# One Transformer-like layer on eight cores: the attention normalizer taken in two halves, and the output bias prepared after the attention

## The chip, the cores and the metric

The kernel runs on the 8 cores of one Trainium2 chip. Each core works on one of the 8 sequences of the batch, with its own copy of all weights, and no core talks to another. The metric is the device time in microseconds (us) of the slowest core.

## The reference

For each sequence x (2048 tokens by 1024 features), the reference computes an attention block and a gated feed-forward block, each on a layer norm and each with a residual:

```python
x = x + _L0_attn_ref(_layernorm(x), Wq, Wk, Wv, Wo, bo)   # 16 heads of 64, rope on q and k, causal
#   sim = q @ k.T * 64 ** -0.5; masked to j <= i; attn = softmax(sim); out = (attn @ v) @ Wo + bo
x = x + _L0_ffn_ref(_layernorm(x), W_r, W_k, W_v, mu_r, mu_k)
#   xr, xk = mu * x + (1 - mu) * x_prev (the token before)
#   out = sigmoid(xr @ W_r.T) * (square(relu(xk @ W_k.T)) @ W_v.T)
```

## The kernel before, in words

The program is a list of operations, each put on one engine's in-order queue by `A(engine, function, reads, writes)`. The reads and writes are names of tokens, not addresses. From them a small scheduler sets the semaphore waits: an operation waits for the last writer of each token it reads, and for the last writer and all readers since of each token it writes. The order on each queue is the order of the calls. `pe` is TensorE, `act` ScalarE, `dve` VectorE, `sp` is the DMA queue that POOL issues, and `sync` the one that SyncE issues. A DMA of the `sp` queue waits until all earlier DMAs of that queue have landed, unless both belong to one batch, and whoever waits for a DMA of a batch waits for the whole batch.

The stages on one core are: layer norm and transposes (0 to 90 us in the trace), q and k projections with rope, the attention (about 247 to 657 us), the Wo projection with the residual add, second layer norm and transposes (667 to 757 us), and the feed-forward block.

The attention works on pairs of heads p = 0 to 7, and in each pair on four query blocks of 512, ic = 0 to 3. Such a unit (p, ic) has 4 ic + 4 steps, one for each block J of 128 keys. A step takes scores for both heads (L474, L479; mask added by L485, L488 on the diagonal), one exponential on ScalarE (L491), and four matmuls into a PSUM buffer psO: `pv` (L505) puts the weighted values into partitions 0 to 63 and `pd` (L513), with a matrix of ones, the sums of the exponentials into partitions 64 to 127. Head A has columns 0 to 511 of psO, head B columns 512 to 1023. The A matmuls of a step stand ahead of the B ones. Even ic uses psO0 and odd ic psO1, so that the two buffers alternate. Scores are issued one step ahead.

When a unit is through, its tail follows (`tail_maker`): the reciprocal of the sums into DENl (L523), the multiply for head A into the ao tile (L526), the multiply for head B into aotmp (L531), and a DMA that moves aotmp to partitions 64 to 127 of ao (L534). The tail is issued after the scores of the next unit's second step. A unit's first `pv` needs the tail of the unit that used the same psO before. All of ao is one token, and so a multiply for head A also waits for the aotmp move of the unit before it.

The bias bo is loaded as a row (L565) into bo32, which a memset has cleared (L563), and is split into two bf16 rows boHi (L567) and boLo (L569), which two matmuls with ones add to each tile of the Wo projection (L606, L610). bo32, boHi and boLo lie where the k values of pairs 4 and 5 were. These four steps are issued at the start of pair 7, between the tail of unit (6, 3) and that of unit (7, 0). After the attention come, on the `sp` queue, the load of Wo (L580, into the place of the k values of pairs 0 to 3) and the reload of x as the residual (L586), 14 tiles as one batch and then tiles 4 and 5, which lie over the exponentials' buffers. In the Wo projection (L600) the residual add is L614.

Of the kernel before, what the change touches and what calls it, by code (L numbers as in the profile page):

```python
# [158 lines left out]
def _build_nc(upto=99, taps=()):  # L159
# [7 lines left out]
    bo_t = nc.dram_tensor("bo", [C], F32, kind="ExternalInput")  # L167
# [38 lines left out]
    bo32 = sb("bo32", [128, 1024], F32, 167936)  # L206
    boHi = sb("bohi", [128, 1024], BF16, 172032)
    boLo = sb("bolo", [128, 1024], BF16, 174080)
# [18 lines left out]
    DENl = sb("denl", [128, 1024], F32, 218048)  # L227
# [14 lines left out]
    A = s.add  # L242
# [29 lines left out]
    for cb in range(CC):  # L272
        e, f, rd, wr = wload(WA, 1024 * cb, wq_t, 128 * cb, f"waq{cb}")
        A("sp", f, reads=rd, writes=wr, is_dma=True, name=f"ld_wq{cb}", batch="wq")
    for cb in range(CC):
        e, f, rd, wr = wload(WB, 1024 * cb, wk_t, 128 * cb, f"wbk{cb}")
# [89 lines left out]
    for j in range(TT):  # L366
# [3 lines left out]
          writes=[f"xring{j % 4}"], is_dma=True, name=f"ldx{j}", batch=f"x{j // 2}")  # L370
# [56 lines left out]
    for cb in range(CC):  # L427
        A("sp", (lambda cb=cb: lambda g: g.dma_start(WA[:, 1024 * cb:1024 * (cb + 1)],
                                                     wv_t[128 * cb:128 * (cb + 1), :]))(),
          reads=[], writes=[f"wav{cb}", f"waq{cb}"], is_dma=True, name=f"ld_wv{cb}", batch="wv")  # L430
# [29 lines left out]
    def unit_ctx(p, ic):  # L460
            psO = psO0 if ic % 2 == 0 else psO1
            otokA = "ps4" if ic % 2 == 0 else "ps6"
            otokB = "ps5" if ic % 2 == 0 else "ps7"
            nJ = 4 * ic + 4

            def emit_scores(J, slot):
                i0 = max(512 * ic, 128 * J)
                w = 512 * (ic + 1) - i0
                sreg = psA if J % 2 == 0 else psB
                stokA = "ps0" if J % 2 == 0 else "ps2"  # L470
                stokB = "ps1" if J % 2 == 0 else "ps3"
                es, etok = Er[slot], f"E{slot}"
                diag = J >= 4 * ic
                A("pe", (lambda p=p, J=J, i0=i0, w=w, sreg=sreg, diag=diag: lambda t: t.matmul(  # L474
                    sreg[:, 0:w], D_kt[0:64, 2048 * p + 128 * J:2048 * p + 128 * J + 128],
                    C_qt[0:64, 2048 * p + i0:2048 * p + i0 + w], start=True, stop=not diag,
                    tile_position=(0, 0)))(),
                  reads=[f"kt_p{p}", f"qt_p{p}"], writes=[stokA, f"qt_r{p}", f"kt_r{p}"], name=f"sA{p}_{ic}_{J}")
                A("pe", (lambda p=p, J=J, i0=i0, w=w, sreg=sreg, diag=diag: lambda t: t.matmul(  # L479
                    sreg[:, 512:512 + w], D_kt[64:128, 2048 * p + 128 * J:2048 * p + 128 * J + 128],  # L480
                    C_qt[64:128, 2048 * p + i0:2048 * p + i0 + w], start=True, stop=not diag,
                    tile_position=(64, 0)))(),
                  reads=[f"kt_p{p}", f"qt_p{p}"], writes=[stokB, f"qt_r{p}", f"kt_r{p}"], name=f"sB{p}_{ic}_{J}")
                if diag:
                    A("pe", (lambda sreg=sreg: lambda t: t.matmul(  # L485
                        sreg[:, 0:128], idb[:, :], mnegb[:, :], start=False, stop=True))(),
                      reads=["idb", "mnegb"], writes=[stokA], name=f"mA{p}_{ic}_{J}")
                    A("pe", (lambda sreg=sreg: lambda t: t.matmul(  # L488
                        sreg[:, 512:640], idb[:, :], mnegb[:, :], start=False, stop=True))(),
                      reads=["idb", "mnegb"], writes=[stokB], name=f"mB{p}_{ic}_{J}")  # L490
                A("act", (lambda sreg=sreg, es=es, w=w: lambda sc: sc.activation(  # L491
                    es[:, :].rearrange("p (a b) -> p a b", a=2)[:, :, 0:w],
                    sreg[:, :].rearrange("p (a b) -> p a b", a=2)[:, :, 0:w],
                    AF.Exp, scale=0.125))(),
                  reads=[stokA, stokB], writes=[etok, stokA, stokB], name=f"ex{p}_{ic}_{J}")

            def emit_pv(J, slot):
                i0 = max(512 * ic, 128 * J)
                w = 512 * (ic + 1) - i0
                rel = i0 - 512 * ic  # L500
                es, etok = Er[slot], f"E{slot}"
                for hb, otok, ecol, ocol in ((0, otokA, 0, 0), (1, otokB, 512, 512)):
                    h = 2 * p + hb
                    A("pe", (lambda J=J, h=h, w=w, rel=rel, es=es, ecol=ecol, ocol=ocol, psO=psO, nJ=nJ:
                             lambda t: t.matmul(  # L505
                        psO[0:64, ocol + rel:ocol + rel + w],
                        E_v[:, 1024 * J + 64 * h:1024 * J + 64 * h + 64],
                        es[:, ecol:ecol + w],
                        start=(J == 0), stop=(J == nJ - 1), tile_position=(0, 0),
                        skip_group_check=True))(),  # L510
                      reads=[etok, f"vsb{J}"], writes=[otok], name=f"pv{p}_{ic}_{J}_{hb}")
                    A("pe", (lambda J=J, w=w, rel=rel, es=es, ecol=ecol, ocol=ocol, psO=psO, nJ=nJ:
                             lambda t: t.matmul(  # L513
                        psO[64:128, ocol + rel:ocol + rel + w],
                        ones128[:, 0:64],
                        es[:, ecol:ecol + w],
                        start=(J == 0), stop=(J == nJ - 1), tile_position=(0, 64),
                        skip_group_check=True))(),
                      reads=[etok, "ones"], writes=[otok], name=f"pd{p}_{ic}_{J}_{hb}")


            def tail_maker(p=p, ic=ic, psO=psO, otokA=otokA, otokB=otokB):
                A("dve", (lambda psO=psO: lambda v: v.reciprocal(  # L523
                    DENl[64:128, :], psO[64:128, :]))(),
                  reads=[otokA, otokB], writes=["denl"], name=f"rcp{p}_{ic}")
                A("dve", (lambda p=p, ic=ic, psO=psO: lambda v: v.tensor_mul(  # L526
                    B_ao[0:64, 2048 * p + 512 * ic:2048 * p + 512 * ic + 512],
                    psO[0:64, 0:512], DENl[64:128, 0:512]))(),
                  reads=[otokA, "denl", "h1t"], writes=["ao"], name=f"nmA{p}_{ic}")
                at_sl = slice(512 * (ic % 2), 512 * (ic % 2) + 512)  # L530
                A("dve", (lambda p=p, ic=ic, psO=psO, at_sl=at_sl: lambda v: v.tensor_mul(  # L531
                    aotmp[0:64, at_sl], psO[0:64, 512:1024], DENl[64:128, 512:1024]))(),
                  reads=[otokB, "denl"], writes=[f"aot{ic % 2}", otokB], name=f"nmB{p}_{ic}")
                A("sync", (lambda p=p, ic=ic, at_sl=at_sl: lambda sy: sy.dma_start(  # L534
                    B_ao[64:128, 2048 * p + 512 * ic:2048 * p + 512 * ic + 512],
                    aotmp[0:64, at_sl]))(),
                  reads=[f"aot{ic % 2}"], writes=["ao"], is_dma=True, name=f"amv{p}_{ic}")
            return emit_scores, emit_pv, tail_maker
# [16 lines left out]
    for i, (p, ic, J) in enumerate(steps):  # L555
        if i + 1 < len(steps):
            do_scores(i + 1)
        if (p, ic) != prev_unit:
            if unit_tail[0] is not None:
                unit_tail[0](); unit_tail[0] = None  # L560
            prev_unit = (p, ic)
            if p == 7 and ic == 0:
                A("dve", lambda v: v.memset(bo32[0:64, :], 0.0),  # L563
                  reads=["kt_r4", "kt_r5"], writes=["bo32"], name="bo_z")
                A("sp", lambda g: g.dma_start(bo32[0:1, :], bo_t.ap()),  # L565
                  reads=["bo32"], writes=["bo32"], is_dma=True, name="bo_ld")
                A("dve", lambda v: v.tensor_copy(boHi[0:64, :], bo32[0:64, :]),  # L567
                  reads=["bo32"], writes=["bohi"], name="bo_hi")
                A("dve", lambda v: v.tensor_sub(boLo[0:64, :], bo32[0:64, :], boHi[0:64, :]),  # L569
                  reads=["bo32", "bohi"], writes=["bolo"], name="bo_lo")  # L570
        emitters[(p, ic)][1](J, i % 3)
        if J == 4 * ic + 3:
            unit_tail[0] = emitters[(p, ic)][2]
# [5 lines left out]
    for cb in range(CC):  # L579
        A("sp", (lambda cb=cb: lambda g: g.dma_start(Wo_sb[:, 1024 * cb:1024 * (cb + 1)],  # L580
                                                     wo_t[128 * cb:128 * (cb + 1), :]))(),
          reads=["kt_r0", "kt_r1", "kt_r2", "kt_r3"],
          writes=[f"wo{cb}"], is_dma=True, name=f"ld_wo{cb}", batch="wo")

    for j in list(range(0, 4)) + list(range(6, 16)) + [4, 5]:
        A("sp", (lambda j=j: lambda g: g.dma_start(Ax[:, 1024 * j:1024 * (j + 1)],  # L586
                                                   x_t[128 * j:128 * (j + 1), :]))(),
          reads=[], writes=[f"xt{j}"] + x_deps[j], is_dma=True, name=f"ldx2_{j}",
          batch="xr2" if j not in (4, 5) else None)


    tt_order = [15, 14, 13, 12, 11, 10, 9, 8, 7, 6, 5, 4, 0, 3, 2, 1]
    pend2 = []
# [265 lines left out]
```

How the kernel before makes its waits and increments, by code:

```python
            def body(eng):  # L129
                for op in per_eng[eng_name]:
                    for pkey in sorted(op.resolved_waits):
                        val = op.resolved_waits[pkey]
                        if marks.get((eng_name, pkey), 0) >= val:
                            continue
                        marks[(eng_name, pkey)] = val
                        eng.wait_ge(sems[pkey], val)
                    ins = op.fn(eng)
                    if op.is_dma:
                        ins.then_inc(sems[self.semkey(op)], 16)
                    elif op.inc_needed:
                        ins.then_inc(sems[self.semkey(op)], 1)
# [663 lines left out]
        def syb(sy):  # L805
            bodies["sync"](sy)
            for k in sorted(qtot):
                sy.wait_ge(sems[k], qtot[k])
```

## Time and profile before

| | us |
|---|---|
| two timed runs | 976.04, 992.12 |
| their median | 984.08 |
| the profiled execution's own time | 973.93 |
| its span, first to last instruction, slowest core (core 4) | 972.4 |
| spans of the eight cores | 960.6 to 972.4 |

TensorE is busy for 754.7 us of the span (78%), VectorE for 579.3 (60%), ScalarE for 436.2 (45%). The 32 reciprocals of L523 are the costliest group of instructions with 209.9 us. A busy share says how much an engine did, not who waited for it; for that one has to look at the waits and the timeline.

### The profile page before, as it was taken

The page shows a single profiled execution, that of the slowest core. Times are in us where ns is not written, and L with a number is a line of the kernel's source. Part 1 is how long each engine was busy: PE and PEld are TensorE (multiplying, and loading weights), DVE is VectorE, ACT ScalarE, POOL GpSimd, SP SyncE. Part 2 cuts the span into 40 slices and gives each one's busy share as a digit, 9 for nine tenths or more (in the row PEclk, how much of TensorE's full clock was granted, in tenths as well). Part 3 has the DMA queues.
Part 4 walks back from the last instruction along what each step waited for, and adds up shares of the span by engine and source line. Part 5 has one row for each costly group of instructions (what it writes and reads, how often), then busy time and mean ns, then how long its engine had stood idle before and what let it go on. Part 6 is the DMA issues. An engine that isn't in the chain of part 4 may idle for free.

```text
span 972.4 us, 12909 instructions; the slowest of 8 cores (960.6 to 972.4 us)
## 1 busy us (share of the span) xinstructions
PE 754.7 (78%) x4246; PEld 299.8 (31%) x4288; DVE 579.3 (60%) x740; ACT 436.2 (45%) x580; POOL 42.9 (4%) x83
## 2 busy tenths in 40 slices
PE   0115999979998787878787878685999399497998
PEld 0113444433333222222222222121333144143443
DVE  3454442563554848484848575834788888055587
ACT  3444331321246676767676767480444233122200
POOL 3100001000000000000000000130000100101000
PEclk9999999999999898989899989795999699798999
DMA  7961337320000000000000000581000400400533
GB/s 174 188 166 38 76 77 130 87 65 2 3 4 3 7 6 7 5 9 4 9 4 9 4 9 4 92 297 58 1 1 1 87 1 0 87 1 10 121 152 152
DMA packets 21121, 52.30 MB, mean 54 GB/s; under 512 B 3360, under 2 KB 5408, under 8 KB 21056
## 3 DMA queue, kind: packets, MB, share of 16 engines
q0 software_dynamic: 10816, 24.20, 12.4%
q1 hardware_dynamic: 8704, 23.07, 7.7%
q10 hardware_dynamic: 1536, 4.20, 1.9%
q8 instruction: 36, 0.59, 0.3%
q14 instruction: 29, 0.24, 0.1%
HBM read 47.26 MB, written 8.39 MB: 57 GB/s over the span
## 4 chain that ended last, share of the span: by engine, by line
PE 57%; DVE 13%; ACT 13%; DMA 9%; issue 5%; POOL 0%; DVEq 0%; ACTq 0%; SPq 0%; POOLq 0%
ACT er L491 11%; PE psO L505 11%; DVE denl L523 6%; DMA xri<-x 5%; PE psA L474 5%; PE psO L402 4%; DMA swp<-qraw 3%; PE psO L768 3%; PE psO L697 3%; PE psB L600 3%; PE psA L352 3%; PE psB L352 2%; PE psA L402 2%; PE psA L600 2%; PE psO L723 2%
## 5 line engine op out<-in xcount | busy, mean ns | idle before, releaser
L523 DVE RECIPROCAL denl<-psO 64x1024 f32<-64x1024 f32 x32 | 209.9, 6561 | 120.5 <-PE psO L513 120.2
L505 PE MATMUL psO<-er,vsb 128*64 128x512 bf16 (+3 forms) x640 | 184.3, 368 | 78.8 <-ACT er L491 48.1
L491 ACT ACTIVATE er<-psA 128x1024 bf16<-128x1024 f32 (+1 forms) x160 | 150.2, 939 | 137.3 <-PE psA L479 94.7
L513 PE MATMUL psO<-er,ones 128*64 128x512 bf16 (+3 forms) x640 | 189.9, 378 | 0.0
L491 ACT ACTIVATE er<-psB 128x1024 bf16<-128x1024 f32 (+2 forms) x160 | 136.0, 850 | 13.7 <-PE psB L488 8.4
L505 PEld LDWEIGHTS psO<-er,vsb 128*64 128x64 bf16 x640 | 47.9, 109 | 150.1 <-issue 143.1
L320 PE MATMUL psO<-idb,hs 128*128 128x128 bf16 x128 | 16.2, 306 | 73.1 <-ACT hs L305 70.7
L474 PE MATMUL psA<-qt,kt 64*128 64x512 bf16 (+1 forms) x160 | 61.6, 385 | 0.0
L479 PE MATMUL psA<-qt,kt 64*128 64x512 bf16 (+1 forms) x160 | 61.6, 385 | 0.0
L418 DVE TENSOR_TENSOR swp<-swp,sinb 128x2048 bf16<-128x2048 bf16 x16 | 19.6, 1226 | 67.7 <-DMA swp<-qraw 59.5
L479 PE MATMUL psB<-qt,kt 64*128 64x512 bf16 (+2 forms) x160 | 56.9, 355 | 0.3
L474 PE MATMUL psB<-qt,kt 64*128 64x512 bf16 (+2 forms) x160 | 56.9, 356 | 0.0
L513 PEld LDWEIGHTS psO<-er,ones 128*64 128x64 bf16 x640 | 47.2, 110 | 0.0
L739 DVE TENSOR_TENSOR ka<-ka 128x512 bf16<-128x512 bf16 x32 | 13.6, 425 | 50.8 <-ACT ka L735 50.7
L600 PE MATMUL psA<-wosb,ao 128*128 128x512 bf16 x120 | 32.0, 411 | 11.2 <-DMA ao<-aotmp 10.7
L282 DVE TENSOR_REDUCE stats<-xri 128x1 f32<-128x1024 f32 x16 | 19.4, 1213 | 28.3 <-DMA xri<-x 28.3
L410 ACT CAST qraw<-psO 128x512 bf16<-128x512 f32 x32 | 18.8, 586 | 38.9 <-PE psO L402 17.3
L352 PE MATMUL psA<-wa,h1t 128*128 128x512 bf16 x124 | 30.3, 398 | 7.6 <-DVE vsb L359 6.9
L286 ACT ACTIVATE vsb<-ax 128x1024 bf16<-128x1024 f32 x16 | 16.9, 1057 | 42.7 <-DVE ax L614 42.7
L320 PEld LDWEIGHTS psO<-idb,hs 128*128 128x128 bf16 x128 | 12.4, 138 | 76.6 <-issue 76.6
L723 PE MATMUL psA<-xkr,wktsb 128*128 128x512 bf16 x63 | 18.6, 458 | 20.8 <-DMA wktsb<-wkt 14.4
L474 PEld LDWEIGHTS psA<-qt,kt 64*128 64x128 bf16 x160 | 14.9, 93 | 60.8 <-issue 60.8
(129 smaller groups left out, 1189.6 us busy)
## 6 DMA issues: line engine op xcount, KB each, us to landing
xri<-x SPq DMA_DIRECT2D x16, 512.0 KB, 6.6
ax<-x POOLq DMA_DIRECT2D x16, 512.0 KB, 11.1
out<-ax SPq DMA_DIRECT2D x16, 512.0 KB, 2.7
swp<-qraw ACTq DMA_DIRECT2D x24, 128.0 KB, 2.3
swp<-qraw SPq DMA_DIRECT2D x24, 128.0 KB, 2.5
wa<-wq POOLq DMA_DIRECT2D x8, 256.0 KB, 13.8
wb<-wk POOLq DMA_DIRECT2D x8, 256.0 KB, 13.7
wa<-wv POOLq DMA_DIRECT2D x8, 256.0 KB, 10.5
```

The costliest lines, as they stand in the source:

```text
L352: return t.matmul(ps[:, o:o + 512], B_h1t[:, 2048 * cb + 128 * tt:2048 * cb + 128 * tt + 128], WA[:, 1024 * cb + 512 * half:1024 * cb + 51 ...
L402: return t.matmul(ps[:, o:o + 512], Wsb[:, 1024 * cb + 128 * co:1024 * cb + 128 * co + 128], B_h1t[:, 2048 * cb + 512 * tch:2048 * cb + 51 ...
L474: A("pe", (lambda p=p, J=J, i0=i0, w=w, sreg=sreg, diag=diag: lambda t: t.matmul(sreg[:, 0:w], D_kt[0:64, 2048 * p + 128 * J:2048 * p + 12 ...
L479: A("pe", (lambda p=p, J=J, i0=i0, w=w, sreg=sreg, diag=diag: lambda t: t.matmul(sreg[:, 512:512 + w], D_kt[64:128, 2048 * p + 128 * J:204 ...
L491: A("act", (lambda sreg=sreg, es=es, w=w: lambda sc: sc.activation(es[:, :].rearrange("p (a b) -> p a b", a=2)[:, :, 0:w], sreg[:, :].rear ...
L505: lambda t: t.matmul(psO[0:64, ocol + rel:ocol + rel + w], E_v[:, 1024 * J + 64 * h:1024 * J + 64 * h + 64], es[:, ecol:ecol + w], start=( ...
L513: lambda t: t.matmul(psO[64:128, ocol + rel:ocol + rel + w], ones128[:, 0:64], es[:, ecol:ecol + w], start=(J == 0), stop=(J == nJ - 1), t ...
L523: A("dve", (lambda psO=psO: lambda v: v.reciprocal(DENl[64:128, :], psO[64:128, :]))(), reads=[otokA, otokB], writes=["denl"], name=f"rcp{ ...
L600: A("pe", (lambda tt=tt, half=half, cb=cb, slot=slot: lambda t: t.matmul(slot[0][:, slot[1]:slot[1] + 512], B_ao[:, 2048 * cb + 128 * tt:2 ...
L697: A("pe", (lambda tt=tt, half=half, cb=cb, slot=slot: lambda t: t.matmul(slot[0][:, slot[1]:slot[1] + 512], B_xr[:, 2048 * cb + 128 * tt:2 ...
L723: A("pe", (lambda dk=dk, tch=tch, cb=cb, slot=slot: lambda t: t.matmul(slot[0][:, slot[1]:slot[1] + 512], WkT_sb[:, 1024 * cb + 128 * dk:1 ...
L768: A("pe", (lambda tt=tt, half=half, dk=dk, slot=slot: lambda t: t.matmul(slot[0][:, slot[1]:slot[1] + 512], B_ka[:, 2048 * dk + 128 * tt:2 ...
```

## The change

The reciprocal of a tail is taken in two halves: columns 0 to 511 (head A), then the multiply for head A, then columns 512 to 1023 (head B), then the multiply for head B. The first half reads only head A's token. The multiply for head A now also writes head A's token. And the four bias steps are issued after the whole attention, behind the Wo load and the reload of x.

```diff
             def tail_maker(p=p, ic=ic, psO=psO, otokA=otokA, otokB=otokB):
                 A("dve", (lambda psO=psO: lambda v: v.reciprocal(
-                    DENl[64:128, :], psO[64:128, :]))(),
-                  reads=[otokA, otokB], writes=["denl"], name=f"rcp{p}_{ic}")
+                    DENl[64:128, 0:512], psO[64:128, 0:512]))(),
+                  reads=[otokA], writes=["denl"], name=f"rcpA{p}_{ic}")
                 A("dve", (lambda p=p, ic=ic, psO=psO: lambda v: v.tensor_mul(
                     B_ao[0:64, 2048 * p + 512 * ic:2048 * p + 512 * ic + 512],
                     psO[0:64, 0:512], DENl[64:128, 0:512]))(),
-                  reads=[otokA, "denl", "h1t"], writes=["ao"], name=f"nmA{p}_{ic}")
+                  reads=[otokA, "denl", "h1t"], writes=["ao", otokA], name=f"nmA{p}_{ic}")
                 at_sl = slice(512 * (ic % 2), 512 * (ic % 2) + 512)
+                A("dve", (lambda psO=psO: lambda v: v.reciprocal(
+                    DENl[64:128, 512:1024], psO[64:128, 512:1024]))(),
+                  reads=[otokB], writes=["denl"], name=f"rcpB{p}_{ic}")
...
             prev_unit = (p, ic)
-            if p == 7 and ic == 0:
-                A("dve", lambda v: v.memset(bo32[0:64, :], 0.0),
-                  reads=["kt_r4", "kt_r5"], writes=["bo32"], name="bo_z")
-                A("sp", lambda g: g.dma_start(bo32[0:1, :], bo_t.ap()),
-                  reads=["bo32"], writes=["bo32"], is_dma=True, name="bo_ld")
-                A("dve", lambda v: v.tensor_copy(boHi[0:64, :], bo32[0:64, :]),
-                  reads=["bo32"], writes=["bohi"], name="bo_hi")
-                A("dve", lambda v: v.tensor_sub(boLo[0:64, :], bo32[0:64, :], boHi[0:64, :]),
-                  reads=["bo32", "bohi"], writes=["bolo"], name="bo_lo")
...
+    A("dve", lambda v: v.memset(bo32[0:64, :], 0.0), reads=["kt_r4", "kt_r5"], writes=["bo32"], name="bo_z")
+    A("sp", lambda g: g.dma_start(bo32[0:1, :], bo_t.ap()),
+      reads=["bo32"], writes=["bo32"], is_dma=True, name="bo_ld")
+    A("dve", lambda v: v.tensor_copy(boHi[0:64, :], bo32[0:64, :]),
+      reads=["bo32"], writes=["bohi"], name="bo_hi")
+    A("dve", lambda v: v.tensor_sub(boLo[0:64, :], bo32[0:64, :], boHi[0:64, :]),
+      reads=["bo32", "bohi"], writes=["bolo"], name="bo_lo")
```

On VectorE, around the start of pair 7, the kernel before has the tail of unit (6, 3), the bias steps (bo is bo32), and the tail of unit (7, 0):

```order
L523 RECIPROCAL denl<-psO 64x1024 [waits s_dve,s_pe]
L526 TENSOR_TENSOR ao<-psO,denl 64x512 [waits s_dve,s_syncq]
L531 TENSOR_TENSOR aotmp<-psO,denl 64x512
L563 MEMSET bo_65 64x1024
L567 CAST bohi<-bo_65 64x1024 [waits s_spq]
L569 TENSOR_TENSOR bolo<-bo_65,bohi 64x1024 [waits s_dve]
L523 RECIPROCAL denl<-psO 64x1024 [waits s_pe]
```

With the change, VectorE has at the end of the attention the tail of unit (7, 3), the bias steps, and the first residual adds of the Wo projection:

```order
L523 RECIPROCAL denl_90<-psO1 64x512 [waits s_dve,s_pe]
L526 TENSOR_TENSOR ao_56<-psO1,denl_90 64x512 [waits s_dve,s_syncq]
L531 RECIPROCAL denl_90<-psO1 64x512 [waits s_dve,s_pe]
L534 TENSOR_TENSOR aotmp_92<-psO1,denl_90 64x512 [waits s_dve]
L585 MEMSET bo32_65 64x1024
L588 CAST bohi_66<-bo32_65 64x1024 [waits s_spq]
L590 TENSOR_TENSOR bolo_67<-bo32_65,bohi_66 64x1024 [waits s_dve]
L615 TENSOR_TENSOR ax_54<-ax_54,psA 128x512 [waits s_pe]
```

The bias steps have gone from between two tails of the attention to behind the last one, and each tail has one more instruction and two more waits.

On POOL's DMA queue, from the load of wv to that of W_r:

```order
 L428 DMA wa<-wv 128x1024 x8
-L565 DMA bo_65<-bo 1x16x64
-L580 DMA wosb<-wo 128x1024 x8
-L586 DMA ax<-x 128x1024 x16
-L649 DMA wrtsb<-wrt 128x1024 x8
-L712 DMA wktsb<-wkt 128x1024 x8
-L757 DMA wvtsb<-wvt 128x1024 x8
-L796 UNCONDITIONAL_BRANCH
+L574 DMA wosb<-wo 128x1024 x8
+L580 DMA ax<-x 128x1024 x16
+L586 DMA bo_65<-bo 1x16x64
+L650 DMA wrtsb<-wrt 128x1024 x8
```

The bias load has moved from ahead of the Wo load to behind the reload of x; the Wo load now follows the wv load, and what it waits for by itself is the last scores of pairs 0 to 3.

## Rows read from the trace of the kernel before

**Rows 1.** Waits of TensorE, 246 to 657 us: total, times, longest (us).
```profile
PE psO L505 <- DVE ao L526: 29.7, 8, 5.9
```

**Rows 2.** Timeline at a pair boundary: start us, us, instruction [idle <-releaser].
```profile
362.53 6.56 DVE L523 RECIPROCAL denl<-psO 64x1024 f32<-64x1024 f32 x1 [9.49 <-PE psO L513]
...
369.26 0.68 DVE L526 TENSOR_TENSOR ao<-psO,denl 64x512 bf16<-64x512 f32 x1 [0.17 <-DVE denl L523]
369.87 0.67 DVE L531 TENSOR_TENSOR aotmp<-psO,denl 64x512 bf16<-64x512 f32 x1
370.09 0.61 PE L505 MATMUL psO<-er,vsb 128*64 128x512 bf16 x1 [3.39 <-DVE ao L526]
...
370.69 0.60 PE L505 MATMUL psO<-er,vsb 128*64 128x512 bf16 x1
```

**Rows 3.** Timeline of TensorE at a later boundary.
```profile
514.45 0.38 PE L505 MATMUL psO<-er,vsb 128*64 128x512 bf16 x1 [3.40 <-DVE ao L526]
...
515.05 0.38 PE L505 MATMUL psO<-er,vsb 128*64 128x512 bf16 x1 [0.19 <-DVE aotmp L531]
```

**Rows 4.** Timeline of VectorE: reciprocals of units (3,3), (4,3), (6,3), (7,3).
```profile
458.97 6.56 DVE L523 RECIPROCAL denl<-psO 64x1024 f32<-64x1024 f32 x1 [10.14 <-PE psO L513]
...
506.89 6.56 DVE L523 RECIPROCAL denl<-psO 64x1024 f32<-64x1024 f32 x1 [9.86 <-PE psO L513]
...
602.73 6.56 DVE L523 RECIPROCAL denl<-psO 64x1024 f32<-64x1024 f32 x1 [10.14 <-PE psO L513]
...
656.99 6.56 DVE L523 RECIPROCAL denl<-psO 64x1024 f32<-64x1024 f32 x1 [9.56 <-PE psO L513]
```

**Rows 5.** Timeline, 610 to 626 us: VectorE and TensorE.
```profile
610.90 0.91 DVE L563 MEMSET bo<- 64x1024 f32 x1 [0.16 <-issue]
615.80 0.69 DVE L567 CAST bohi<-bo 64x1024 bf16<-64x1024 f32 x1 [3.99 <-DMA bo<-bo]
616.59 1.22 DVE L569 TENSOR_TENSOR bolo<-bo,bohi 64x1024 bf16<-64x1024 f32 x1
617.84 6.56 DVE L523 RECIPROCAL denl<-psO 64x1024 f32<-64x1024 f32 x1
...
625.40 0.61 PE L505 MATMUL psO<-er,vsb 128*64 128x512 bf16 x1 [5.93 <-DVE ao L526]
```

**Rows 6.** Timeline of VectorE: a reciprocal of one column.
```profile
679.46 0.16 DVE L295 RECIPROCAL stats<-stats 128x1 f32<-128x1 f32 x1
```

**Rows 7.** Timeline of TensorE: first psO matmul of unit (5, 2).
```profile
524.48 0.38 PE L505 MATMUL psO<-er,vsb 128*64 128x512 bf16 x1 [0.85 <-ACT er L491]
```

**Rows 8.** Timeline of POOL, 600 to 670 us.
```profile
612.47 0.51 POOL L565 DMA_DIRECT2D bo<-bo  x1 [463.06 <-PE psO L513]
616.25 4.26 POOL L580 DMA_DIRECT2D wosb<-wo  x8 [3.27 <-DMA bo<-bo]
634.14 7.30 POOL L586 DMA_DIRECT2D ax<-x  x14 [13.63 <-DMA wosb<-wo]
658.87 0.53 POOL L586 DMA_DIRECT2D ax<-x  x1 [17.42 <-DMA ax<-x]
662.94 0.53 POOL L586 DMA_DIRECT2D ax<-x  x1 [3.54 <-DMA ax<-x]
```

**Rows 9.** Line L534, 620 to 630 us: the aotmp move during the Wo load.
```profile
DMA to landing us min/median/max: 6.0/6.0/6.0
```

**Rows 10.** Chain that ended last: start us, us, what (the last aotmp move).
```profile
665.14 1.90 DMA ao<-aotmp
```

**Rows 11.** Timeline of TensorE at the start of the Wo projection.
```profile
667.56 3.19 PE L600 MATMUL psA<-wosb,ao 128*128 128x512 bf16 x7 [10.69 <-DMA ao<-aotmp]
...
671.08 0.63 PE L610 MATMUL psA<-bolo,ones 1*128 1x512 bf16 x1
```

**Rows 12.** DMA issues: tile, queue, count, KB each, median us to landing.
```profile
mukb<-muk POOLq DMA_DIRECT2D x1, 4.0 KB, 10.4
```

**Rows 13.** Windows: busy us (instructions) by engine; then clock, DMA share, GB/s.
```profile
370.00:373.00 3.00, 2.91 (x12) 0.72 (x12) 2.83 (x2) 1.00 (x1) 0.00 (x0) 0.50 0.10 22
```

## The prediction

> **What bounds the kernel now.** I read first, of the waits inside the attention stage (247 to 657 us), the ones that TensorE spends at the psO matmuls: eight waits for the multiply that follows a reciprocal, 29.7 us together, the longest 5.9 [rows 1]. Everything the change touches is on that path or at its end. The timeline of one pair boundary shows a wait from inside [rows 2]. Call T the start of the reciprocal of a pair's last unit, (p-1, 3). At T = 362.53 it starts and lasts 6.56; the first multiply starts at T+6.73 and takes 0.68, the second starts at T+7.34 and ends at T+8.01. TensorE finished the short unit (p, 0) meanwhile, wants the same psO buffer for unit (p, 1), and idles 3.39 us until T+7.56. Its second pair of matmuls, into the other half of psO, starts at T+8.16, and this number matters most below. Here it might be thought to be only 0.6 us of matmul behind the first. But at another boundary the clock was still high, the first pair took 0.38, and the second again started at 515.05, T+8.16 with T = 506.89, with a wait of its own of 0.19 for the second multiply [rows 3, 4]. So the release of the second half sets the end of the wait, and the first matters only because it comes a matmul earlier. Seven of the eight waits are of this kind, one for each of pairs 1 to 7 (29.7 less 5.9 is 3.4 each).
>
> The eighth is the 5.93 us one. It is not at a boundary: VectorE's queue ran the bias steps between two tails, memset 610.90, then four us of nothing until the bias row had landed, two casts, and only at 617.84 the reciprocal of unit (7, 0), whose buffer unit (7, 2) waits for until 625.40 [rows 5]. Spacing of the T reciprocals says what it costs in all: 54.26 for the last one, 47.92 for the first shown and 95.84 for the two between, 47.92 each [rows 4].
>
> **Part 1, the split reciprocal.** A reciprocal of one column takes 0.16 [rows 6], one of 1024 columns 6.56, so a column costs 6.26 ns and a half 3.36; the two halves cost 0.16 more than the whole. In the new order each step waits for the one before on VectorE: a wait like that costs 0.17 [rows 2], and the second half now waits for the first multiply because both use denl. From T: 3.36 + 0.17 + 0.68, so the first half of psO is free at T+4.21 (before: T+7.41); + 0.17 + 3.36 + 0.17 + 0.67 = T+8.58 for the second half (before: T+8.01). The first half can start a little before T, as it waits only for its own matmuls, whose other pair is 0.6 at 512 columns and so some 0.1 at the last step's 128; I take +0.5 in place of 0.57. TensorE can do the first pair early, at about T+4.4, then stands at the second pair until T+8.66, since its queue is in order: 0.5 later than now. Seven boundaries: **+3.5**. Below, if the fixed cost or one wait overlaps: 7 x 0.3 = 2.1; above, if one more wait of 0.17 comes in: 7 x 0.7 = 4.9. Gain from the early release: none, because what it allows is 0.2 to 0.4 us of matmul that then is done and waits.
>
> The Trainium skill, page Perfetto Trace Analysis, section Optimizing Scalar/DVE Operations, gives some 125 ns per VectorE instruction on PSUM as fixed access cost. By that price the split adds 0.13 instead of 0.16 at each boundary, so 0.2 us less in all; no run here separates the two.
>
> Next, what gets late behind that. The tail of unit (p, 0) queues behind the tail of (p-1, 3) on VectorE and so ends 8.5 + 0.17 + 8.5 = T+17.2; its buffer is wanted by unit (p, 2), whose first matmul starts 17.59 after T [rows 4, 7], the second pair some 0.2 later (a pair is out of the way in 0.2 to 0.4 at the high clock), and both 0.5 later after the change: T+18.3. Slack 0.9, so no wait there: zero, but thin. The tails of pair 0 have more room and the other units have over 10 us.
>
> **Part 2, the bias steps leave the last pair.** After the change VectorE goes at T+8.67 straight to the tail of (7, 0). The last pair then runs like the others: 54.26 less 47.92. I take **-6.3**, and 0.4 to either side for what the clock does at a boundary (case (d) below).
>
> **Part 3, POOL's queue.** The bias load stood ahead of the Wo load, which starts at 616.25 when it has landed, and that ahead of the residual reload [rows 8]. Gone from there, Wo waits only for the last scores of pair 3, just ahead of T = 458.97 [rows 4]. Wo then loads from about 458.5 to 476.4 (634.14 - 616.25 = 17.9), x from 476 to 501 (24.7 as now). The ends matter to nobody; cover is plenty. But in the Wo load now, the small transfer of an aotmp half took 6.0 us to land and not 1.9 [rows 9, 10]. The one of (3, 3) is issued at T+8.6 and would land at T+14.6; the first multiply of (4, 0) waits for it (both write ao) and is due at T+12.2. So it starts 2.6 late, its unit's tail ends at T+19.8, and (4, 2), due at T+18.3, waits 1.6: **+1.5**. If the transfer lands in under 4 us it is zero; if reload traffic also catches the next, 2.5.
>
> **Part 4, the start of the Wo projection.** Now the last T is 656.99, the last transfer lands 1.90 after 665.14 [rows 10], the Wo matmuls start at 667.56 and the second bias matmul at 671.08, T+14.1 [rows 11]. The tail costs +0.5 here as well: due T+14.6. The moved steps, with the durations that they have now [rows 5, 8]: second multiply ends T+8.5, memset T+8.67 to 9.58, load issued 0.66 later at T+10.24, first cast 3.33 after that at T+13.57, second one starts 0.79 later and takes 1.22: T+15.6, and with 0.15 for the semaphore the matmul starts at T+15.7. So a wait of 1.1. The load itself queues behind the reload of tiles 4 and 5, which need the last exponentials free: two transfers 4.07 apart [rows 8]. They no longer wait for the rest of the reload (which ended at 658.87), so the second is down by about T+8, earlier than the T+10.24 at which the bias load is ready to go. Wo start: 0.5 + 1.1 = **+1.6**, between 0.5 (casts hidden) and 4.
>
> **Sum.** +3.5 - 6.3 + 1.5 + 1.6 = +0.3 us. Against the profiled execution's own 973.93 this is 974.2. The two timed runs are 976.04 and 992.12, their median 984.08; the lower one agrees with the profiled execution, the upper has 16 us that I can't place in this trace. I predict 975.5, between 974.2 and 976.3.
>
> **Rivals.**
> (a) The early release works as it reads: the second half isn't what TensorE stands at. Then seven waits end at T+4.4 and not T+7.56, 3.2 each, -22, and with -6.3 and +1.6 about 947, faster by 2.8%. For it: TensorE's recorded wait names the first multiply. Against: 0.19 of wait for the second, and the same T+8.16 at both clock rates [rows 2, 3]. Beside it, the same section of the Trainium skill says that breaking up VectorE instructions may help where they cause bubbles on other engines while VectorE isn't saturated, which would be this case; the rows show both halves wanted at once. Chance 0.03.
> (b) The bias chain at the Wo start is long. Every microsecond that the bias row takes to land beyond 2.2 goes to the end, as TensorE stands at its bias matmul and VectorE's residual adds are behind the casts. It now takes 3.2; a row just as small took 10.4 in the busy first stage [rows 12]. At 10.4: +7.2, or 981.5, slower by 0.8%. Against: the DMA queues are nearly empty then. Chance 0.10.
> (c) The last pair gains nothing, because the tail of (7, 0) is late for another reason (transfers, the thin slack): 974.2 + 6.3 = 980.5. Chance 0.07.
> (d) The clock. After a boundary's wait TensorE runs at half rate for a while: 0.50 granted in 370 to 373, matmuls 0.61 and not 0.38 [rows 2, 13]. With 0.23 more for each pair of matmuls over the few steps until the rate is back, part of it under ScalarE's work, I put such a stretch at half a microsecond. The early matmul pair splits the idle time in two; that could spare the drop or lengthen it, 7 x 0.5 = 3.5 either way: 971 or 978. Chance 0.15.
>
> The forecast itself has 0.65. The range takes in the bounds of the four terms (-4 to +6), cases (b) to (d), and most of the way to the higher of the two timed runs: 969 to 988. A measurement of this kernel can tell about 2%, 19 us, from no change; only (a) is outside. Faster 0.03, same 0.94, slower 0.03 (for several bad ends of the terms together).
>
> **What the profile after should show.** Right: 64 reciprocals of 512 columns at 3.36; at boundaries a psO matmul pair near T+4.4, then a wait of about 4 us for the second multiply; spacing of T 48.5 in pairs 1 to 7, the last one too; Wo load near 458; a wait of 1 us at the second bias matmul. Wrong: the second pair starts before T+8, the last pair stays above 50, a transfer of aotmp in the loads' time stops more than one unit, or the bias matmuls wait several microseconds.

## The result, and the profile after

The changed kernel is slower by a little: 978.75 us, the median of 28 runs, against 974.76 of 27 runs of the kernel before; the ratio is 1.0035, interval [1.0023, 1.0046], or 3.4 us. (The ratio leaves out executions of either kernel that took some 20 to 60 us longer, and the 992.12 of the two timed runs was one of those; the two medians hold them.) The sum in the forecast had +0.3, and 3.4 is clear of it. The kernel before, run again among the experiments, gave 1.0002 [0.9992, 1.0013].

TensorE's waits in the attention of the changed kernel, on its slowest core (core 3, span 973.9), 246 to 670 us: total, times, longest.

```profile
PE psO L505 <- ACT er L491: 53.1, 117, 1.1
PE psO L505 <- DVE aotmp L534: 22.9, 8, 3.5
```

In place of 29.7 us for the multiply of head A [rows 1], TensorE now waits 22.9 for that of head B. The sum went down, and still nothing was won. The timeline of one pair boundary shows why (T = 412.24; the stretch of [rows 2], one boundary later):

```profile
412.24 3.36 DVE L523 RECIPROCAL denl<-psO 64x512 f32<-64x512 f32 x1 [9.34 <-PE psO L513]
...
415.77 0.68 DVE L526 TENSOR_TENSOR ao<-psO,denl 64x512 bf16<-64x512 f32 x1 [0.17 <-DVE denl L523]
...
416.63 3.36 DVE L531 RECIPROCAL denl<-psO 64x512 f32<-64x512 f32 x1 [0.17 <-PE psB L479]
...
417.32 0.38 PE L505 MATMUL psO<-er,vsb 128*64 128x512 bf16 x1 [0.85 <-ACT er L491]
...
420.09 0.68 DVE L534 TENSOR_TENSOR aotmp<-psO,denl 64x512 bf16<-64x512 f32 x1
...
420.92 0.60 PE L505 MATMUL psO<-er,vsb 128*64 128x512 bf16 x1 [3.19 <-DVE aotmp L534]
```

The first pair of matmuls no longer waits for VectorE and starts at T+5.1. The second, which began at T+8.16 in the kernel before [rows 2, 3], begins at T+8.68. What TensorE needs to go on is later by 0.52. The wait itself did not get longer: it is 3.19 where it was 3.39, but it now has another idle time of 0.85 ahead of it, with a matmul pair of 0.38 between.

Windows across this boundary (busy us by engine; then granted clock, DMA share, GB/s):

```profile
417.00:420.00 3.00, 0.41 (x2) 0.14 (x2) 2.99 (x1) 0.99 (x2) 0.00 (x0) 0.72 0.00 0
420.00:423.00 3.00, 2.08 (x8) 0.45 (x8) 2.74 (x2) 0.78 (x1) 0.00 (x0) 0.50 0.10 22
423.00:426.00 3.00, 3.00 (x18) 0.76 (x16) 2.65 (x3) 1.78 (x3) 0.00 (x0) 0.64 0.02 5
```

2 x (1 - clock) x 3.00 gives the time at half rate, that is at 1.2 and not 2.4 GHz: 1.7 + 3.0 + 2.2 = 6.8 us for this wait. On core 7 of the kernel before, at the same boundary, it is half of that, 3.4:

```profile
414.00:417.00 3.00, 1.97 (x10) 0.56 (x10) 2.82 (x3) 0.32 (x1) 0.00 (x0) 0.76 0.09 22
417.00:420.00 3.00, 3.00 (x18) 0.64 (x14) 3.00 (x1) 2.01 (x3) 0.00 (x0) 0.67 0.00 0
```

POOL's queue, after [rows 8]:

```profile
460.06 4.24 POOL L574 DMA_DIRECT2D wosb<-wo  x8 [312.21 <-PE psO L513]
477.83 7.33 POOL L580 DMA_DIRECT2D ax<-x  x14 [13.54 <-DMA wosb<-wo]
...
659.96 0.53 POOL L580 DMA_DIRECT2D ax<-x  x1 [3.83 <-DMA ax<-x]
665.78 0.51 POOL L586 DMA_DIRECT2D bo<-bo  x1 [5.29 <-DVE bo L585]
```

The loads moved under pair 4, and VectorE there waits for the delayed moves (tails of units (4, 0) and (4, 1); the third line is from the list of waits, 450 to 510 us, and counts unit (4, 2) too):

```profile
475.99 0.68 DVE L526 TENSOR_TENSOR ao<-psO,denl 64x512 bf16<-64x512 f32 x1 [2.62 <-DMA ao<-aotmp]
...
488.32 0.68 DVE L526 TENSOR_TENSOR ao<-psO,denl 64x512 bf16<-64x512 f32 x1 [3.80 <-DMA ao<-aotmp]
```

```profile
DVE ao L526 <- DMA ao<-aotmp: 9.8, 3, 3.8
```

In both profiles of the changed kernel these three multiplies wait on every core, 1.4 to 6.1 us each.

The start of the Wo projection: the bias is ready before it is wanted, so nothing waits [rows 5, 11].

```profile
668.57 1.22 DVE L590 TENSOR_TENSOR bolo<-bo,bohi 64x1024 bf16<-64x1024 f32 x1
```

```profile
670.14 0.63 PE L611 MATMUL psA<-bolo,ones 1*128 1x512 bf16 x1
```

One core is too little for a difference of 3 us. The next table has the mean of all eight cores in every profile (two each of the kernel before and the changed one; the profiles come from several chips). Spacing of pair p is the time between the starts of the first reciprocals of units (p-1, 3) and (p, 3). "To Wo" runs from the last of them to the first Wo matmul, "Wo" from there to the issue of the W_r load. "Half" is the half-rate time, worked out from windows as above: at the seven boundaries together (T+4 to T+24 each), and in the first 20 us of Wo. Where the bias steps are still in pair 7 (before, split only), the last of these windows takes in part of their stall too: 8.5 to 9.0 us at half rate on each core in place of 3.4 or 6.8, so the attention columns of those kernels are not of boundaries alone.

| kernel | pairs 1, 2, 3 | 4 | 5, 6 | 7 | sum | to Wo | Wo | half, att. | half, Wo |
|---|---|---|---|---|---|---|---|---|---|
| before | 47.8 47.9 48.1 | 47.7 | 47.7 47.9 | 52.95 | 340.1 | 10.7 | 86.4 | 35.7 | 7.1 |
| before, again | 47.9 47.9 48.1 | 47.7 | 47.8 47.9 | 52.9 | 340.2 | 10.3 | 85.6 | 36.9 | 5.4 |
| changed | 48.8 48.5 48.6 | 50.0 | 48.6 48.6 | 47.9 | 341.0 | 10.8 | 86.8 | 43.0 | 7.5 |
| changed, again | 48.7 48.5 48.5 | 50.8 | 48.5 48.7 | 48.0 | 341.6 | 10.8 | 87.1 | 42.5 | 8.0 |
| split only | 48.8 48.5 48.6 | 49.3 | 48.6 48.7 | 54.5 | 347.0 | 10.8 | 86.7 | 48.2 | 7.8 |
| move only | 47.7 47.8 48.0 | 47.6 | 47.7 47.9 | 47.35 | 334.1 | 10.3 | 88.6 | 27.3 | 11.4 |
| bias at (6,3) | 47.8 47.9 48.1 | 47.7 | 47.7 48.0 | 47.4 | 334.5 | 10.3 | 88.2 | 29.4 | 11.0 |
| changed, fill | 47.1 47.1 47.4 | 50.2 | 47.2 47.4 | 46.8 | 333.3 | 10.8 | 86.5 | 3.1 | 6.9 |
| bias (6,3), Wo fill | 47.7 47.8 48.0 | 47.7 | 47.7 48.0 | 47.35 | 334.3 | 10.2 | 83.05 | 28.2 | 0 |
| denl tokens | 48.6 48.4 48.3 | 50.8 | 48.3 48.4 | 48.2 | 340.9 | 10.7 | 85.5 | 41.6 | 6.5 |
| ao token | 48.8 48.5 48.6 | 48.3 | 48.9 48.9 | 48.5 | 340.4 | 10.8 | 86.8 | 43.5 | 7.1 |
| ao token, fill | 47.5 47.1 47.4 | 47.2 | 47.1 47.4 | 47.2 | 331.0 | 10.8 | 85.3 | 0 | 4.0 |
| bias (6,3), both fills | 46.7 46.7 47.0 | 46.7 | 46.7 47.0 | 46.4 | 327.0 | 10.2 | 83.1 | 0 | 0 |

### The profile page after: what moved, and what is told of

It is laid out like the page before. It is cut to its first block, busy times and chain, and to the rows that moved or that the text cites. A ratio compares the mean times of both kernels' runs of the same rounds, so it can differ in the third digit from the quotient of the medians.

```text
span 973.9 us, 13082 instructions; the slowest of 8 cores (966.7 to 973.9 us)
## 1 busy us (share of the span) xinstructions
PE 758.5 (78%) x4288; PEld 300.5 (31%) x4288; DVE 587.0 (60%) x772; ACT 436.4 (45%) x580; POOL 42.9 (4%) x83
## 4 chain that ended last, share of the span: by engine, by line
PE 62%; ACT 14%; DVE 10%; DMA 8%; issue 5%; POOL 0%; DVEq 0%; ACTq 0%; SPq 0%; POOLq 0%
ACT er L491 12%; PE psO L505 11%; DMA xri<-x 5%; PE psA L474 5%; PE psO L402 5%; DVE denl L531 3%; PE psA L402 3%; PE psA L352 3%; PE psO L769 3%; PE psO L698 3%; PE psB L402 3%; PE psB L601 3%; PE psB L352 2%; PE psA L601 2%; PE psO L724 2%
## 5 line engine op out<-in xcount | busy, mean ns | idle before, releaser
L523 DVE RECIPROCAL denl<-psO 64x512 f32<-64x512 f32 x32 | 107.5, 3360 | 101.3 <-PE psO L513 99.3
L531 DVE RECIPROCAL denl<-psO 64x512 f32<-64x512 f32 x32 | 107.5, 3360 | 5.5 <-PE psA L479 1.6
L505 PEld LDWEIGHTS psO<-er,vsb 128*64 128x64 bf16 x640 | 47.9, 109 | 149.1 <-issue 142.6
L513 PEld LDWEIGHTS psO<-er,ones 128*64 128x64 bf16 x640 | 47.1, 110 | 0.0
L601 PE MATMUL psA<-wosb,ao 128*128 128x512 bf16 x128 | 33.7, 411 | 10.8 <-DMA ao<-aotmp 10.8
L352 PE MATMUL psA<-wa,h1t 128*128 128x512 bf16 x128 | 33.1, 418 | 8.0 <-DVE vsb L359 8.0
```

The lines of the kernel that those rows point to most:

```text
L352: return t.matmul(ps[:, o:o + 512], B_h1t[:, 2048 * cb + 128 * tt:2048 * cb + 128 * tt + 128], WA[:, 1024 * cb + 512 * half:1024 * cb + 51 ...
L505: lambda t: t.matmul(psO[0:64, ocol + rel:ocol + rel + w], E_v[:, 1024 * J + 64 * h:1024 * J + 64 * h + 64], es[:, ecol:ecol + w], start=( ...
L513: lambda t: t.matmul(psO[64:128, ocol + rel:ocol + rel + w], ones128[:, 0:64], es[:, ecol:ecol + w], start=(J == 0), stop=(J == nJ - 1), t ...
L523: A("dve", (lambda psO=psO: lambda v: v.reciprocal(DENl[64:128, 0:512], psO[64:128, 0:512]))(), reads=[otokA], writes=["denl"], name=f"rcp ...
L531: A("dve", (lambda psO=psO: lambda v: v.reciprocal(DENl[64:128, 512:1024], psO[64:128, 512:1024]))(), reads=[otokB], writes=["denl"], name ...
L601: A("pe", (lambda tt=tt, half=half, cb=cb, slot=slot: lambda t: t.matmul(slot[0][:, slot[1]:slot[1] + 512], B_ao[:, 2048 * cb + 128 * tt:2 ...
```

## Experiments

Ratios are against the kernel before, run on the same chip.

### The split alone

```diff
# the kernel before with the new tail_maker; the bias steps stay at the start of pair 7
```

> Only the tails are changed (halved reciprocals), the bias steps stay at the start of pair 7. Theory S (the split lengthens every pair by what the tail of its predecessor gets longer): 0.6 us for each of seven pairs, 1.1 in place of 0.6 in pair 7, where two longer tails follow each other with the bias steps between, and 0.5 at the start of the Wo projection: +5 us, ratio 1.005, and in the profile pair spacings of some 48.5 (last one 53.9). Rival U (the split is free, and the changed kernel is slower for its moved loads and its bias steps at the start of Wo): ratio 1.000, spacings as before, 47.8.

Measured: 1.0082 [1.0068, 1.0096], 8 us slower. The rival falls, and the sum that I had for the split (+5) was too small: it is 6.8 us in the attention alone, of which 1.6 in pair 7 and 1.6 in pair 4, where no load runs beside it. On core 0 the multiply of head B of unit (3, 3), at the start of pair 4, came 0.46 after its reciprocal and not 0.17; that is 0.3 of the 1.6 of pair 4, and the rest is open.

### The move alone

```diff
# the changed kernel with the tail_maker of before
```

> Only the four bias steps are moved behind the attention, the tails stay whole. Theory S: the last pair 52.95 to 47.9 on the mean core (-5), no collision in pair 4 (the multiply of head A is due 14.9 after the reference reciprocal and the aotmp move lands by 14.3), +1.0 at the second bias matmul: -4 us, ratio 0.996. Rival U: the moved loads and bias steps cost what the last pair gains and 3 us more: ratio 1.003.

Measured: 0.9975 [0.9964, 0.9986], 2.4 us faster, so the rival falls here too. Pair 7 gives 5.6 us, and pair 4 shows no collision. But Wo takes 88.6 and not 86: 2.6 us are given back there, nearly half of the gain, with TensorE's wait before Wo no longer than it was. The half-rate time after the idle start of Wo is 11.4 us and not 7.1 or 5.4.

### The bias steps where VectorE is idle

```diff
-            if p == 7 and ic == 0:
+            if p == 6 and ic == 3:
```

> The kernel before with the four bias steps issued at the start of unit (6, 3) and so behind the tail of (6, 2), where VectorE is idle for nine microseconds, in place of the start of pair 7. Theory S: the last pair falls to 47.9 and nothing appears at the start of Wo: -5 us, ratio 0.995. Rival U says the same of this one but 5 to 8 us between it and the kernel with only the move; theory S says 1.

Measured: 0.9970 [0.9956, 0.9984], less than the 0.995 that I expected. As good as the move, no better: the stall is gone (47.4), and Wo is long again (88.2).

### The changed kernel again

> The changed kernel again. Ratio 1.0035 as on record. What it is for is the profile: between the first Wo matmul and the end the first profile of the changed kernel is 2.2 us longer than that of the kernel before on the mean core (305.1 against 302.9), though from the second bias matmul on the two programs are the same. Theory N (scatter from one execution to the next): the surplus moves by a microsecond or two in this profile and in the others of this call, with no order by kernel. Theory Q (something that the change leaves behind, the clock above all): +2 again here and not for the kernel with only the move.

Measured: 1.0027 [1.0013, 1.0041]. Pair 4 came out at 49.3 to 53.0 on the eight cores; the other spacings repeat within 0.3. The stages behind Wo scatter from core to core by three to seven microseconds in every kernel, most where the W_k load is waited for (14.6 and 18.3 us on two cores of the kernel before, run again), with no order by kernel that I can see.

### The kernel before again

> The kernel before again, for a second profile of its eight cores. Theory N (the Wo phase's 84.8, 87 or 89 us is drawn anew in each execution): its mean moves by a microsecond from 86.4 and all three lengths occur. Theory Q (it hangs on when the attention ended against the clock's last rise, so on the kernel): 84.8 again on about half of the cores, which no core had in the two kernels with the bias steps moved.

Measured: 1.0002. The Wo phase comes in steps: 84.5 to 85, about 87, or 88.5 to 89 us, with 3 to 4, 8 to 9 or 12 to 13 us at half rate. The shortest occurs on 10 of 16 core records of the kernel before, on 2 of 16 of the changed kernel and on none of 16 with the stall of pair 7 removed and whole reciprocals. This speaks for the half of theory Q that says that it hangs on the kernel. That it is the time at which the attention ends is not shown, and by what rule it goes is not settled.

### TensorE kept busy at the boundaries

```diff
+        if p > 0 and ic == 1 and J == 0:
+            for _f in range(12):
+                A("pe", lambda t: t.matmul(psA[:, 0:512], ones128[:, :], C_qt[:, 0:512],
+                                           start=True, stop=True),
+                  reads=["ones", "qt_p0"], writes=["ps0"], name=f"fill{p}_{_f}")
         emitters[(p, ic)][1](J, i % 3)
```

> The changed kernel, with twelve added 128x512 matmuls into psA just before the first value matmul of unit (p, 1), p = 1 to 7, so that TensorE works through most of the boundary's wait; nobody reads their result. Half-rate time at a boundary in the profiles so far is 3.4 or 6.8 us on a core, 4.6 on average in the kernel before (pairs 0 to 6) and 6.2 in the changed one. Theory C (the longer wait costs twice: 0.5 directly, and as much again because it lets the half-rate stretch grow): without the drop the spacing of the pairs falls from 48.6 to 47.9 or below, half-rate time in the attention from 43 us to a few, and the kernel is 4 us faster than the changed one, ratio near 0.999. Rival D (the surplus of the split is all on VectorE, 0.7 to 0.8 a boundary, and the clock has no part in it): spacing stays at 48.5, ratio 1.003.

Measured: 0.9971 [0.9955, 0.9987], 6 us faster than the changed kernel, and theory C holds in the main: the clock has a part. (The kernel gained more than the 0.999 that I expected.) TensorE on core 0 at the boundary with T = 408.27:

```profile
413.28 2.75 PE L567 MATMUL psA<-qt,ones 128*128 128x512 bf16 x12 [0.74 <-ACT er L491]
415.96 0.40 PE L505 MATMUL psO<-er,vsb 128*64 128x512 bf16 x1
...
416.95 0.38 PE L505 MATMUL psO<-er,vsb 128*64 128x512 bf16 x1 [0.58 <-DVE aotmp L534]
```

The second pair still starts at T+8.68, but what follows runs at 0.38 and not 0.60. The clock's window:

```profile
415.00:418.00 3.00, 2.42 (x15) 0.78 (x13) 2.72 (x3) 0.19 (x1) 0.00 (x0) 1.00 0.00 0
```

The spacing falls by 1.1 to 1.6 us a pair (pair 4 aside). The first pair of matmuls starts at T+7.7 here and not at T+5.1, and it costs nothing: the early release of the first half is worth nothing. Pair 4 is still long, 47.5 to 51.9, and six of the eight cores have 3.4 to 6.8 us at half rate in it, all behind the boundary.

### TensorE kept busy before Wo

```diff
+    for _f in range(40):
+        A("pe", lambda t: t.matmul(psA[:, 0:512], ones128[:, :], C_qt[:, 0:512],
+                                   start=True, stop=True),
+          reads=["ones", "qt_p0"], writes=["ps0"], name=f"fillw_{_f}")
```

> The kernel before with the bias steps at the start of unit (6, 3), and forty added matmuls into psA between the last value matmul and the Wo projection; nobody reads their result. Removing the stall of the last pair took 5.5 us out of the attention and only 3 out of the kernel; the Wo phase took 88.2 us on the mean core in place of 86.4, with 11 us at half rate in place of 7. Theory C (that phase's length is set by how long the half rate lasts after its idle start): it falls to 83 us on all cores, -5 us against the same kernel without the matmuls, ratio 0.992. Rival D (the phase's length has another cause, such as the reload or VectorE): it stays between 85 and 89, ratio 0.997.

Measured: 0.9923 [0.9907, 0.9940]. Wo takes 83.0 to 83.1 on all cores. Timeline of TensorE, core 1:

```profile
648.50 8.81 PE L578 MATMUL psA<-qt,ones 128*128 128x512 bf16 x40
658.86 1.89 PE L605 MATMUL psA<-wosb,ao 128*128 128x512 bf16 x8 [1.55 <-DMA ao<-aotmp]
```

Eight Wo matmuls take 1.89 where seven took 3.19 [rows 11]. All of the phase's excess over 83 was the clock.

### A token for each half of denl

```diff
-                  reads=[otokA], writes=["denl"], name=f"rcpA{p}_{ic}")
+                  reads=[otokA], writes=["denlA"], name=f"rcpA{p}_{ic}")
...
-                  reads=[otokA, "denl", "h1t"], writes=["ao", otokA], name=f"nmA{p}_{ic}")
+                  reads=[otokA, "denlA", "h1t"], writes=["ao", otokA], name=f"nmA{p}_{ic}")
```

> The changed kernel with a token of its own for each half of denl, so that the second half of the reciprocal no longer waits for the first multiply to be complete. Tail: 0.24 shorter (an instruction behind another without a wait starts 0.07 before the end of that, with one 0.17 after), so seven boundaries 1.7 us. If theory C holds as well and the wait at a boundary is near the length that decides between 3.4 and 6.8 us at half rate, up to 2 us more: ratio 1.000 to 1.002. Rival E (fixed cost of the second instruction alone, not the waits): no change, 1.003.

Measured: 1.0045 [1.0022, 1.0067], too wide to separate from the changed kernel's 1.0035, and above the 1.000 to 1.002 that I expected. In the profile the second pair of matmuls starts at T+8.54 on all cores, 0.14 earlier and not 0.24, and pairs 1 and 2 are 0.1 to 0.2 shorter where the half-rate time is the same (48.43 against 48.52 in pair 2). So the wait that I removed is 0.14 of the 0.52; rival E falls as well.

### A token for the multiply of head A

```diff
-                  reads=[otokA, "denl", "h1t"], writes=["ao", otokA], name=f"nmA{p}_{ic}")
+                  reads=[otokA, "denl", "h1t"], writes=["aoA", otokA], name=f"nmA{p}_{ic}")
...
-                  reads=["ao", f"wo{cb}"], ...
+                  reads=["ao", "aoA", f"wo{cb}"], ...
```

> The changed kernel with a token of its own for what the multiply of head A writes, which the Wo projection reads as well as the old one; so a multiply no longer waits for the aotmp move of the unit before. Theory S (Wo load and reload, now under pair 4, delay these moves, and the moves the multiplies): pair 4 falls from 50.0 and 50.8 in the two profiles to 49.3, what it has with the split alone, and all cores have the same there; ratio 1.002. Rival F (pair 4 is long for another reason, the loads slow TensorE or ScalarE themselves): pair 4 stays at 50 to 51 with the same spread, 1.0035.

Measured: 1.0011 [1.0000, 1.0022], and pair 4 is down to 48.0 to 49.0. Theory S holds for pair 4: it is 1.7 to 2.5 us shorter than in the two profiles of the changed kernel. It is also 1.0 below the 49.3 that I expected, as six cores have only 3.4 us at half rate there. The pairs together are just 0.6 to 1.2 us shorter, since pairs 5 to 7, now at 6.8 us at half rate on all cores, take 0.2 to 0.6 more each.

> The same with the twelve matmuls at each boundary, so that the clock stays up and pair 4 can be read without it: it was 47.5 to 51.9 on the eight cores with the matmuls and the old token, against 47.1 in the pairs around it. Theory S: 47.1 to 47.5 on all cores, 3 us off on the mean core and ratio 0.994. Rival F: 50 as before, 0.997.

Measured: 0.9893 [0.9876, 0.9909]. Pair 4 is 47.14 on seven cores and 47.33 on one, with the loads still beside it. So they slow no engine, and the collision was the token: 50.2 - 47.2 = 3.0 us on the mean core, the half rate that the late multiplies brought in pair 4 with it. On the two cores where the clock did not fall in pair 4 it is 0.35 and 1.15. The kernel gained more than the 0.994 that I expected; the pairs account for 2.3 us on the mean core, and the rest is open.

### The version that beats both

> Whole reciprocals, bias steps at the start of unit (6, 3), the twelve matmuls at each boundary and the forty before the Wo projection: the version that the runs point to. Against the changed kernel with the twelve matmuls its pair spacing tells what the split costs when the clock has no part. Theory S: 0.5 less, 46.6 in place of 47.1, the Wo phase 83.0; kernel about 13 us faster than before, ratio 0.987. Rival G (with TensorE kept busy the split's early first half does pay, as the waits are longer than the added work): spacing 47.1 or more.

Measured: 0.9822 [0.9802, 0.9842], 17 us faster than the kernel before, where I expected 13. Against the split with the same fill, the spacing is 46.67 and not 47.14. The split's own price is 0.47 a boundary; rival G falls.

## Why the prediction was wrong, step by step

**What set the end of the wait: right.** The second half of psO decides; the first is released early for nothing. It was shown three ways: T+8.16 became T+8.68 where +0.5 was forecast, the added matmuls delayed the first pair and the second still started at T+8.68, and whole reciprocals are 0.47 a boundary better when the clock is held. Rival (a) is out. The first pair came at T+5.1 and not T+4.4, and the wait behind it is 3.2 and not 4, which changes nothing in the sum. The rule of the Trainium skill beside it (Perfetto Trace Analysis, Optimizing Scalar/DVE Operations), that breaking up VectorE instructions may help where they cause bubbles, goes the other way here, since TensorE asks for both parts within one matmul pair. The fixed cost of the second reciprocal is 2 x 3.360 - 6.561 = 0.16 us, as taken.

**Part 1, +3.5: too small, and this is the step that failed.** Five boundaries away from pairs 4 and 7 cost 3.4 together, 0.7 each. The VectorE part was right with 0.5. The rest is the clock, which I had as case (d), at half a microsecond either way and a chance of 0.15, and as a thing apart from the sum, where it counts for nothing. It is a term of the sum. With the clock held by the added matmuls these five pairs take 46.79 on average with whole reciprocals and 47.25 with halves, 0.46 more. Without them it is 47.90 and 48.59: the clock costs 1.11 a boundary before and 1.34 after, the other 0.23. The half-rate time of a wait comes in two sizes. In the kernel before, 28 of 80 records (five boundaries, eight cores, two profiles) have 6.8 us and 52 have 3.4; in the changed kernel 64 have 6.8. The mean rose from 4.6 to 6.1 us. Where the kernel before shows both, the larger one costs 0.3 to 0.7 more, by pair (pair 1: 47.5 and 48.25; pair 5: 47.7 and 47.9). Why the changed boundary draws the larger one more often is open: its last wait is the shorter one (3.19 against 3.39), but the stretch with little work around it is longer.

**Part 2, -6.3: right mechanism, too large.** It was read on core 4, the slowest one, whose last pair took 54.26; only two of the eight cores are like that, the others have 52.4 to 52.9. Without the stall pair 7 takes 47.4: 5.6 us on the mean core. With the split's own price in it, 52.9 became 47.9, -5.0.

**Part 3, +1.5: right mechanism, too small.** Pair 4 rose by 2.7, and by about 2.0 beyond the 0.7 that each pair pays. The multiply of (4, 0) began 2.6 late on the slowest core, as forecast. But I had one tail held (2.5 us if a second is), and gave more than one as a sign of being wrong: all cores have three. With the boundaries' clock held the collision is 3.0 on the mean core, and between 0.35 and 4.7 on single cores; the larger ones have 3.4 to 6.8 us at half rate behind it. The move's time to land under the loads varies as well, 5.9 to 7.1 us on the slowest core.

**Part 4, +1.6: wrong in what it named.** The bias row landed faster than I had it: its first cast started 2.0 us after the issue and not 3.3, and the second was ready 0.3 before its matmul. The start costs 0.3. In its place came 0.9 in the Wo phase, again from the clock, which the sum had at nothing here too: the short version of the phase has become rare.

**The sum.** Mean of two profiles each: pairs +1.1, to Wo +0.3, Wo +0.9, before the first of these reciprocals +0.4, behind Wo +0.7 (of spans of 966.5 and 969.9), together the 3.4 that the runs show. The last two are within what cores scatter by, and I can't lay them to the change. Of the 3.1 between this and the +0.3 of the forecast, the clock makes up the most: an estimate of 2.5, from 0.23 at each of seven boundaries and 0.9 in Wo. The reading of one core in Part 2 is 0.7, the further tails of Part 3 are 0.5, and the scatter of the last two is 1.1; the start of Wo, 0.3 and not 1.6, takes 1.3 off. The forecast's 975.5 was also pulled up towards the 992.12 of the two timed runs; against the median of 974.76 it stands for +0.7. Where the two parts are run alone, they give +8.0 and -2.4; that they don't add to 3.4 is for one part pair 7, where the split costs 1.6 with the stall and 0.6 without it.

**Why Wo starts at half rate for 4, 9 or 13 us** stays open: it goes with the kernel, perhaps with when its attention ends, but no run varied that alone.

## What to carry to other kernels

When a wait is for two halves, ask which one the waiting engine takes last, and how soon it asks for it after the first: splitting the producer helps only if there is work for the time between. A wait of TensorE has two prices, its length and the half-rate stretch behind it; both belong in the sum, and a gain upstream can be given back by the second. Read stalls on all cores, not on the slowest, and look at what an earlier transfer's traffic does to small moves that share one dependency name.

## What the runs showed of the hardware

TensorE's granted clock was 0.50 for 3.4 or for 6.8 us around the boundaries' waits of 3.1 to 3.4 us, hardly anything between, and around the wait of 10.3 to 12.0 us before Wo half rate lasted 3 to 4, 8 to 9 or 12 to 13 us into the work. Twelve matmuls that nobody reads, 2.75 us, kept it at 1.00 through every boundary, and forty kept it so before Wo. The Trainium skill (TensorE: Matmul & The Clock Gate, HAM oscillation) says that a kernel with a long idle gap in each round pays the throttle each time; the trace agrees, at seven boundaries of seven on every core of the kernel before and of the changed one.

A 64 KB move took 1.9 us alone and up to 7.1 beside 256 and 512 KB loads (slowest core of the changed kernel), while the engines were not slowed: with the token and the clock out of the way pair 4 took 47.14, as pairs 2 and 5 did.
